# Path attention on one core: score products moved to the other half of the array and set between the keys' products, queries and H in 32x32 tiles, output projection packed

## The chip, the cores and the metric

One core of a Trainium2 chip runs the whole program. The metric is the device time in microseconds (us) of one execution. Three runs of the kernel before took 3199.73, 3212.51 and 3212.89 us; the median is 3212.51 us. All times below that are read from a trace come from one further execution under the profiler, which took 3214.47 us.

## The reference, cut to what matters

The program embeds 16 x 256 tokens (adaptive embedding, width 256), adds a causal "path attention" with 16 heads of width 16, and adds a mixture of 8 experts. The change touches the attention alone:

```python
w = w * jax.lax.rsqrt(jnp.sum(jnp.square(w), -1, keepdims=True) + EPS_NORM)
C = jnp.einsum('bhtd,bhsd->bhts', w, w) * beta[:, :, None, :]
L = jnp.where(tri_s, C, 0.0) + jnp.eye(T, dtype=x.dtype)
Rhs = jnp.where(tri_s, jnp.einsum('bhtd,bhjd->bhtj', w, k), 0.0)
A = jax.scipy.linalg.solve_triangular(L, Rhs, lower=True, unit_diagonal=True)
qw = jnp.where(tri, jnp.einsum('bhid,bhtd->bhit', q, w), 0.0)
S = jnp.einsum('bhid,bhjd->bhij', q, k) - jnp.einsum('bhit,bhtj->bhij', qw, beta[..., None] * A)
P = jax.nn.softmax(logits, axis=-1)
o = jnp.einsum('bhij,bhjd->bhid', P, v)
return o.transpose(0, 2, 1, 3).reshape(B, T, D) @ Wo
```

The kernel does not solve the 256 x 256 triangle. It walks over chunks of 32 tokens; for each it inverts the 32 x 32 triangle I + beta (w w^T) and carries the keys of all earlier chunks forward by a small matrix per head (H), so that a chunk's scores are products of corrected queries with corrected keys.

## The kernel before, in words

The attention is `attend`. It has 16 batches of 8 chunks (c = 0 to 7). One "slot" is one chunk; a loop of 8 iterations holds 2 batches, so 16 slots j. All 16 heads are handled together: 4 groups g of 4 heads, a head on 32 partitions. Each engine runs its own hand-written list of steps in each slot, and all order between engines is by counting semaphores (`after`).

In slot j TensorE (PE) does, in this order:
- `weights_T(j-1)` (L1183): transposes the weights of the chunk before; waits for ScalarE's exponentials.
- `solved(j+1)` (L1126), into the PSUM tile pB; waits until VectorE has emptied pB (`hat`).
- in c = 1 and 2 `gram_w_of(n+2, 0 or 1)` (L1100), into pA: the w w^T products of the batch after next.
- `scores(j)`: L1150 (against all keys so far, 32(c+1) columns), L1153 (own chunk), L1155 (mask), for two halves b of the groups, each half with its own semaphore.
- for c < 7 `keys_of(j)`: L1163 and L1166, the keys carried forward, with the same column counts.
- `gram_kq_of(j+2)` (L1112), into pA; `out_of` (L1198) in c = 1 and 5; `hats(j+1)` (L1135), the corrected queries and H, into pB; a second `weights_T`; `through_wo` (L1205), the output projection, in c = 2 and 6.

These matmuls are 64 x 64: head pair 0 reads partitions 0 to 63 and writes PSUM partitions 0 to 63, pair 1 the other half. So two of the four 64 x 64 quadrants of the array are used. An fp32 matmul shows as two MATMUL records in a trace.

VectorE (DVE) does for each slot `weighed(j+1)` (L1264, L1266), `peaks(j, 0)` and `peaks(j, 1)` (L1278, row maxima of the scores), `triangles(j+2)` (L1256, L1258), `hats(j+1)` (L1272, L1273). ScalarE (ACT) does the exponentials (L1422), `move_keys` (L1428), the copies of the transposes (L1442) and, in c = 1 and 2, the copy of the w grams (L1412, signal `copied_w`).

Beside this runs the inversion of the 32 x 32 triangles, one triangle per lane (partition), on GpSimd (POOL) and VectorE. Its steps for batch n+2 begin in slot c = 6: POOL scales the lanes (L993), which waits for the DMAs `lane_M` and `lane_beta`; then DVE does `lane_solve` u = 6 down to 0 (L1310, L1313) in c = 6 and 7. The step u = 6 waits for L993, and it stands ahead of `peaks(j)` in DVE's list. Then follow for the same batch, one slot number later counted as n+1: POOL L1009 and DVE L1323, L1320 in c = 7 and 0, POOL L1020 (two halves) in c = 0 and 1, DVE L1328 (`lane_left`, two halves) in c = 2, POOL L1030 (two halves) after it, DVE L1333 (`lane_right`, two halves) in c = 3, signal `l_done`. In POOL's list the copy `own_keys_of(4)` (L988), without which `scores(4)` can't start, stands behind both L1030.

SyncE (SP) issues every DMA of the stage in one queue: `store_grams` (L849), `load_w` (L838, L840), `store_inverses` (L861), `load_lanes` (L853, and 16 small loads L857), `load_inverses` (L865), values (L869), features (L830 to L834). The lanes of L993 are the grams of the same batch n+2, stored by L849 and read back by L853.

Of the kernel before, what the change touches and what calls it, by code (L numbers as in the profile page):

```python
# [692 lines left out]
def attend(nc, sems, loaded, consts, F_d, tm_d, n_d, x_d, h_d, wo, h2_d):  # L693
# [9 lines left out]

    NP2 = 2
# [3 lines left out]
    with ExitStack() as ctx:  # L708
# [43 lines left out]
        T2 = sb("T2", [P, 4 * NG, HP])  # L752
        OT = sb("OT", [P, NG, P])
        hres = sb("hres", [P, NP2, NA, D])
        h2s = sb("h2s", [P, NA, D])
        wo_s = sb("wo_s", [P, NG, D])
# [13 lines left out]
        vps = pB[:, 0:NG * 64].rearrange("p (g n) -> p g n", g=NG)  # L770
        hps = pB[:].rearrange("p (g z h n) -> p g z h n", g=NG, z=2, h=HH)
# [25 lines left out]
        NCLEAR, NREADY, NPADDED = 9, 18, 4  # L797
# [20 lines left out]
        def _(sp):  # L818
# [27 lines left out]
            def store_grams(it, n):  # L846

                for h in range(HG):
                    sp.dma_start(lanes_of(n_d, it, n).rearrange("(h l) (t s) -> h t l s", h=HG, s=CH)[h],  # L849
                                 NPs[r4(h)].rearrange("p c g a s -> p (c g a) s")).then_inc(n_out.sem, 16)  # L850
# [40 lines left out]
            for h in range(HG):  # L891
                signal = loaded if h == 0 else wo_in
                sp.dma_start(wo_s[r4(h, DH)], wo.rearrange("(g h e) n -> h e g n", g=NG, h=HG)[h]).then_inc(signal.sem, 16)
# [13 lines left out]
            with sp.Fori(0, B // 2) as it:  # L907
                for n in range(-1, 5):
                    ahead[n] = (it * 2 + (n + B)) % B
                for n in range(2):  # L910
                    after(sp, it, copied_w, 2 * (n + 2) + 1)
# [16 lines left out]
                    after(sp, it, gram_kq, NCH * n + NCH - 1)  # L928
# [13 lines left out]
        def _(pool):  # L942
# [9 lines left out]
            pool.memset(wo_s[:], 0.0).then_inc(consts.sem, 1)  # L952
# [22 lines left out]
            pool.memset(T2[:], 0.0).then_inc(cleared.sem, 1)  # L975
# [65 lines left out]
            def normalise(it, i):  # L1041
                after(pool, it, sums, i)
                after(pool, it, ot, i - 1)
                pool.tensor_tensor(out=T2[:, :, 0:DH], in0=T1[:, :, 0:DH], in1=rec[:].unsqueeze(2).broadcast_to([P, 4 * NG, DH]),
                                   op=ALU.mult).then_inc(scaled.sem, 1)
# [40 lines left out]
        def _(pe):  # L1086
            mm = nc.tensor.matmul

            def gram_w_of(it, n, a):

                if a == 0:
                    after(pe, it, w1_in, n)
                after(pe, it, copied_w, 2 * n + a - 1)
                gate(pe, pe_passed)
                for q in range(4):
                    t = slice(CH * q, CH * (q + 1))
                    for g in range(NG):
                        at = CH * (NG * q + g)
                        for i in range(2):
                            last = mm(pA[pair(i), at:at + CH], Fwb[pair(i), g, a, q, :, :], Fw[pair(i), g, a, t], start=True, stop=True)  # L1100
                last.then_inc(gram_w.sem, 1)

            def gram_kq_of(it, e):
                n, c, a, q = chunk(e)
                t = slice(CH * q, CH * (q + 1))
                if c == 0:
                    after(pe, it, f_in, n)
                after(pe, it, rw, e - 1)
                gate(pe, pe_passed)
                for g in range(NG):  # L1110
                    for i in range(2):
                        last = mm(gkq[pair(i), g, :].rearrange("p (b m t) -> p b m t", b=2, m=2), Wb[pair(i), n % 2, g, a, q, :, :],  # L1112
                                  Fs[pair(i), n % 2, g, a, :, t].rearrange("p m (b t) -> p b m t", b=2), start=True, stop=True)
                last.then_inc(gram_kq.sem, 1)

            def solved(it, e):
# [4 lines left out]
                after(pe, it, hat, e - 1)  # L1121
# [7 lines left out]
            def hats(it, e):  # L1129
# [3 lines left out]
                for g in range(NG):  # L1133
                    for i in range(2):
# [4 lines left out]
            def scores(it, e):  # L1139
                n, c, a, q = chunk(e)  # L1140
                w = CH * (c + 1)
                after(pe, it, hat, e)
                after(pe, it, own_keys, e)
                after(pe, it, moved, 7 * n + c - 1)
                for b in range(2):
                    after(pe, it, weight[b], e - 1)
                    gate(pe, pe_passed)
                    for g in (2 * b, 2 * b + 1):
                        for i in range(2):
                            mm(pS[pair(i), b, g % 2, 0:w], Qh[pair(i), e % 2, g, :, :], KS[pair(i), e % 2, g, 0:w], start=(g % 2 == 0), stop=False)  # L1150
                    for g in (2 * b, 2 * b + 1):
                        for i in range(2):
                            mm(pS[pair(i), b, g % 2, w - CH:w].rearrange("p (b t) -> p b t", b=2), UZ[pair(i), e % 2, g, 0, :, :], RW[pair(i), e % 4, g, 0:2, DH:CH],  # L1153
                               start=False, stop=False)
                    last = mm(pS[:, b, :, w - CH:w], identb[:], future[:], start=False, stop=True)  # L1155
                    last.then_inc(score[b].sem, 1)

            def keys_of(it, e):
                n, c, a, q = chunk(e)
                w = CH * (c + 1)  # L1160
                for g in range(NG):
                    for i in range(2):
# [998 lines left out]
```

## Time and profile before

| | us |
|---|---|
| runs (median of 3) | 3212.51 |
| the profiled execution | 3214.47 |
| its span, first to last instruction | 3212.7 |
| PE busy in the span | 2802.5 |
| DVE, POOL, ACT busy | 1368.2, 1227.3, 985.6 |
| attention: 16 batches, first to last `solved` | 554.0 to 1680.2 |

The span has an embedding part up to about 550 us, the attention up to about 1690 us, then routing and the experts. "Busy" counts the time in which at least one record of a group runs. A line of an engine in order of time gives its start, its length, the engine, the line of the kernel, the operation, out<-in with sizes and the count merged, and in brackets the idle time before it and what ended it. A row of a stretch (its first and last us) gives its length, then for PE, PE's weight loads, DVE, ACT and POOL the busy time with the count of records, then the mean granted TensorE clock (1 is full), the DMA share and GB/s. A row of a group gives busy us in all and the mean ns of one behind the first bar.

### The profile page before, as it was taken

To read this page: it belongs to the slowest core of one execution; us is meant where nothing else is said; L and a number is where in the kernel's file an instruction comes from. 1 tells how busy PE (TensorE), PEld (TensorE's weight loads), DVE (VectorE), ACT (ScalarE), POOL (GpSimd) and SP (SyncE) were. 2 spreads that over 40 slices of the span, in tenths; PEclk is the share of its full clock that TensorE was granted. 3 is DMA by queue.
4 is the path that set the end of the run, shared out by engine and by line. 5 is a ranking of instruction groups with operands and counts; after the bars stand their busy time and mean duration, and the time that the engine had idled before them with its cause. 6 is when DMAs were issued, how large, how long until landed. Compare 5 with 4: busy or idle time off the path is not lost. (4 is left out here: it accounts for less than half of the span.)

```text
span 3212.7 us, 79591 instructions
## 1 busy us (share of the span) xinstructions
PE 2802.5 (87%) x26946; PEld 2248.2 (70%) x26947; DVE 1368.2 (43%) x3762; ACT 985.6 (31%) x1940; POOL 1227.3 (38%) x1315
## 2 busy tenths in 40 slices
PE   5878752899999988999996999799999999999996
PEld 3555541787777777878775777677777777777775
DVE  3665552545555555555553444422222222222221
ACT  3656530333333333333333333312222122222221
POOL 4444444433433344343332333333333333333332
PEclk9888875989889898898988888899999999999998
DMA  2333344333434443343444232211111111111112
GB/s 50 111 91 101 92 117 96 75 75 79 86 86 88 89 91 75 75 92 87 85 96 115 90 98 86 89 31 32 32 32 33 33 33 33 33 33 33 33 33 75
DMA packets 435326, 225.73 MB, mean 70 GB/s; under 512 B 284891, under 2 KB 417456, under 8 KB 433026
## 3 DMA queue, kind: packets, MB, share of 16 engines
q1 hardware_dynamic: 399554, 180.35, 22.5%
q0 software_dynamic: 35584, 42.43, 8.5%
q8 instruction: 172, 2.82, 0.4%
q14 instruction: 16, 0.13, 0.0%
HBM read 138.94 MB, written 87.95 MB: 71 GB/s over the span
## 5 line engine op out<-in xcount | busy, mean ns | idle before, releaser
L1976 PE MATMUL pD<-W,hT 114*128 x1620 | 374.4, 381 | 6.2 <-DVE hT L2032 6.2
L1976 PEld LDWEIGHTS pD<-W,hT 114*128 114x128 f32 x1620 | 309.5, 191 | 68.0 <-issue 6.4
L1959 PE MATMUL pH<-W,xT 128*128 x1080 | 333.7, 451 | 1.3 <-ACT xT L2059 1.3
L1959 PE MATMUL pV<-W,xT 128*128 x1080 | 332.1, 450 | 0.0
L2064 ACT ACTIVATE sl<-pH 128x682 f32<-128x682 f32 x135 | 99.8, 739 | 616.6 <-PE pH L1959 616.6
L1959 PEld LDWEIGHTS pH<-W,xT 128*128 128x128 f32 x1080 | 205.5, 190 | 88.7 <-issue 3.4
L1422 ACT ACTIVATE Ps<-pS,nm 128x224 f32<-128x224 f32 (+7 forms) x512 | 161.5, 378 | 310.8 <-DVE nm L1278 309.8
L1959 PEld LDWEIGHTS pV<-W,xT 128*128 128x128 f32 x1080 | 194.6, 190 | 78.4
L1928 POOL DMA_INDIRECT sum_scratch<-y,sidx x135 | 214.9, 1592 | 71.1 <-issue 71.1
L1442 ACT ACTIVATE PT<-pT 128x512 f32<-128x512 f32 (+1 forms) x194 | 115.3, 595 | 373.6 <-PE pT L1183 373.6
L2032 DVE COPY hT<-pT 114x256 f32<-114x256 f32 x135 | 57.3, 425 | 342.7 <-PE pT L1968 342.7
L2027 DVE TENSOR_TENSOR g<-sl,pV 128x682 f32<-128x682 f32 x135 | 116.9, 866 | 201.6 <-PE pV L1959 201.6
L1183 PE MATMUL pT<-ident,Ps 128*128 128x128 f32 (+3 forms) x776 | 133.8, 300 | 78.2 <-ACT PT L1442 46.4
L1150 PE MATMUL pS<-KS,Qh 64*64 64x32 f32 (+7 forms) x2048 | 188.9, 305 | 1.3 <-issue 1.3
L1919 POOL TENSOR_TENSOR step<-zero 128x1 f32<-128x1 f32 x137 | 26.4, 193 | 386.5 <-DMA sum_scratch<-y,sidx 372.4
L1645 PE MATMUL pU<-xT,W12s 128*114 128x256 f32 x768 | 171.9, 385 | 0.0
L237 POOL DMA_INDIRECT E<-in_emb,idx x152 | 145.9, 960 | 53.7 <-issue 53.5
L1183 PEld LDWEIGHTS pT<-ident,Ps 128*128 128x128 f32 (+3 forms) x776 | 83.9, 134 | 114.3 <-issue 94.4
L1920 POOL DMA_INDIRECT xs<-xn_scratch,gidx x137 | 136.1, 994 | 71.1 <-issue 70.1
L1645 PEld LDWEIGHTS pU<-xT,W12s 128*114 128x114 f32 x768 | 137.4, 181 | 28.4
L1278 DVE TENSOR_REDUCE nm<-pS 128x2 f32<-128x64 f32 (+7 forms) x256 | 111.9, 453 | 100.7 <-PE pS L1155 100.0
L1126 PE MATMUL pB<-RW,Xb 64*64 64x64 f32 x2064 | 96.1, 237 | 56.6 <-issue 40.3
(274 smaller groups left out, 5450.0 us busy)
## 6 DMA issues: line engine op xcount, KB each, us to landing
heads_scratch<-FT SPq DMA_DIRECT2D x16, 1536.0 KB, 5.1
Fs<-heads_scratch SPq DMA_DIRECT2D x36, 512.0 KB, 5.0
W<-in_w SPq DMA_DIRECT2D x16, 684.0 KB
Fw<-heads_scratch SPq DMA_DIRECT2D x19, 512.0 KB, 5.0
Qb<-heads_scratch SPq DMA_DIRECT2D x72, 128.0 KB, 4.8
Wb<-heads_scratch SPq DMA_DIRECT2D x72, 128.0 KB, 4.5
xt_scratch<-NPs SPq DMA_DIRECT2D x72, 128.0 KB, 2.6
lane_M<-xt_scratch SPq DMA_DIRECT2D x18, 512.0 KB, 4.0
```

Of the source, the lines that this page charges most:

```text
L237: pool.indirect_dma_start(out=E[:, a, EO[i]:EO[i] + EW[i]], out_offset=None, in_=emb[i], in_offset=bass.IndirectOffsetOnAxis(ap=idx[:, a, ...
L1150: mm(pS[pair(i), b, g % 2, 0:w], Qh[pair(i), e % 2, g, :, :], KS[pair(i), e % 2, g, 0:w], start=(g % 2 == 0), stop=False)
L1183: last = pe.transpose(pT[0:w, g, :], Ps[:, e % 2, g, P * second:P * second + w], ident3[:])
L1278: dve.tensor_reduce(out=nm[:, e % 2, 2 * b:2 * b + 2], in_=pS[:, b, :, 0:CH * (c + 1)], axis=X, op=ALU.max, negate=True).then_inc(peak[b]. ...
L1422: last = act.activation(Ps[:, e % 2, g, 0:CH * (c + 1)], pS[:, b, g % 2, 0:CH * (c + 1)], ACT.Exp, bias=nm[:, e % 2, g:g + 1])
L1442: act.activation(dst[:, :, :, q, :].rearrange("p g h t -> p (g h) t"), pT[0:w].rearrange("p g (h t) -> p (g h) t", t=CH), ACT.Copy).then_i ...
L1645: last = mm(pU[0:HT, t % 4, m, :], W12s[:, c, m, t * HT:(t + 1) * HT], xT[:, c, :], start=(c == 0), stop=(c == KC - 1))
L1920: pool.indirect_dma_start(out=xs[:], out_offset=None, in_=xn_d, in_offset=bass.IndirectOffsetOnAxis(ap=gidx[:], axis=0)).then_inc(gathered ...
L1928: pool.indirect_dma_start(out=acc_d, out_offset=bass.IndirectOffsetOnAxis(ap=sidx[:], axis=0), in_=y[:], in_offset=None, compute_op=ALU.ad ...
L1959: last = mm(bank[:, i, 0:HH], xT[:, c, :], W12[:, DS(e, 1), c, m, i * HH:(i + 1) * HH].rearrange("p o n -> p (o n)"), start=(c == 0), stop ...
L1976: last = mm(pD[:, 0:D], hT[:, t, :], W3[:, DS(e, 1), t, :].rearrange("p o n -> p (o n)"), start=(t == 0), stop=(t == NHT - 1))
L2027: dve.tensor_tensor(g[:, 0:HF].rearrange("p (i n) -> p i n", i=2), sl[:], pV[:, :, 0:HH], ALU.mult).then_inc(hidden.sem, 1)
```

## The change

- `scores` and `keys_of` become one function. The scores of head pair i leave on the other half of the PSUM partitions (`pair(1 - i)`), and each scores' matmul is followed by the keys' matmul of the same pair and group. Everything that later reads the scores' heads swaps them back (`h ^ 2`).
- `hats` in 32 x 32 tiles: 4 heads each, 64 columns wide.
- `out` and the projection: the normalised output is packed by pairs of groups, so that `through_wo` has 2 matmuls and not 4. `solved` writes to pA, the w grams to pO.
- The w grams of batch n+2 are taken in c = 0 and 4 (before: c = 1 and 2), between the products of `gram_kq`. ScalarE's copy of them moves with them.
- PE's order within a slot is now scores and keys, `hats(j+1)`, `out_of`, grams; DVE's `hats` comes right behind `peaks`; `lane_left(1)` and several `lane_solve` steps go behind `triangles`.
- SP's list in each batch is reordered.

```diff
@@ SP
                 for n in range(2):
+                    store_half(it, n - 1, 1)
+                    after(sp, it, l_done, 2 * (n + 1) + 1)
+                    gate(sp, sp_passed)
+                    store_inverses(it, n + 1)
                     after(sp, it, copied_w, 2 * (n + 2) + 1)
                     gate(sp, sp_passed)
                     store_grams(it, n + 2)
                     load_w(it, n + 3)
-                    store_half(it, n - 1, 1)
-                    after(sp, it, l_done, 2 * (n + 1) + 1)
+                    after(sp, it, x_out, n + 1)
                     gate(sp, sp_passed)
-                    store_inverses(it, n + 1)
+                    load_inverses(it, n + 1)
                     after(sp, it, n_out, n + 2)
                     gate(sp, sp_passed)
                     load_lanes(it, n + 2)
-                    after(sp, it, x_out, n + 1)
-                    gate(sp, sp_passed)
-                    load_inverses(it, n + 1)
                     after(sp, it, va_in, n)
...
@@ PE
-                    for i in range(2):
-                        last = mm(pB[pair(i), P * g:P * g + 112], RW[pair(i), e % 4, g, 2:4, :],
-                                  UZ[pair(i), e % 2, g].rearrange("p z h n -> p (z h n)")[:, 0:112], start=True, stop=True)
+                    for h in range(HG):
+                        last = mm(hps[r4(h), g, h % 2], RW[r4(h), e % 4, g, 2 + h % 2, :], UZ[r4(h), e % 2, g, :, h % 2, :], start=True, stop=True)
...
-                            mm(pS[pair(i), b, g % 2, 0:w], Qh[pair(i), e % 2, g, :, :], KS[pair(i), e % 2, g, 0:w], start=(g % 2 == 0), stop=False)
+                            mm(pS[pair(1 - i), b, g % 2, 0:w], Qh[pair(i), e % 2, g, :, :], KS[pair(i), e % 2, g, 0:w], start=(g % 2 == 0), stop=False)
+                            if carry:
+                                mm(pK[pair(i), b, g % 2, 0:w], Hb[pair(i), e % 2, g, :, :], KS[pair(i), e % 2, g, 0:w], start=(g % 2 == 0), stop=False)
...
-                for g in range(NG):
-                    last = mm(pO[:, 0:D], OT[:, g, :], wo_s[:, g, :], start=(g == 0), stop=(g == NG - 1))
+                for x in range(2):
+                    last = mm(pO[:, 0:D], OT[:, x, :], wo_s[:, x, :], start=(x == 0), stop=(x == 1))
...
                     weights_T(it, j - 1, 0)
                     solved(it, j + 1)
-                    if c in (1, 2):
-                        gram_w_of(it, n + 2, c - 1)
-                    scores(it, j)
-                    if c < NCH - 1:
-                        keys_of(it, j)
...
-                    gram_kq_of(it, j + 2)
+                    scores_and_keys(it, j)
+                    hats(it, j + 1)
                     if c == 1:
                         out_of(it, 2 * n - 1)
                     elif c == 5:
                         out_of(it, 2 * n)
-                    hats(it, j + 1)
+                    if c in (0, 4):
+                        grams_of(it, j + 2, n + 2, c // 4)
+                    else:
+                        grams_of(it, j + 2)
@@ DVE
                     peaks(it, j, 0)
                     peaks(it, j, 1)
+                    hats(it, j + 1)
...
-                    if c == 2:
-                        lane_left(it, n + 1, 1)
...
                     triangles(it, j + 2)
...
-                    hats(it, j + 1)
-                    if c == 3:
+                    if c == 2:
+                        lane_left(it, n + 1, 1)
+                    elif c == 3:
                         lane_right(it, n + 1, 1)
@@ ACT
                     weights_T(it, j - 1, 0)
-                    if c in (1, 2):
-                        grams_of(it, n + 2, c - 1)
                     weigh(it, j, 0)
                     weigh(it, j, 1)
                     if c < NCH - 1:
                         move_keys(it, j)
+                    if c in (0, 4):
+                        grams_of(it, n + 2, c // 4)
```

SP's queue for one batch, in the kernel before (xt_scratch and lane_M are the grams going out and coming back as lanes, bx_scratch and Xb the inverses):

```order
L849 DMA xt_scratch<-NPs 32x32x32
...
L838 DMA Fw<-heads_scratch 128x8x128
L840 DMA Fwb<-heads_scratch 16x32x32
...
L877 DMA h_scratch<-h2s 128x256
...
L861 DMA bx_scratch<-lane_X 128x1024
...
L853 DMA lane_M<-xt_scratch 128x1024
...
L857 DMA lane_beta<-heads_scratch 8x32
...
L865 DMA Xb<-bx_scratch 32x32x32
```

And in the changed kernel, where L852 is the grams' store, L841 and L843 the loads of w, L856 and L860 the lanes:

```order
L880 DMA h_scratch<-h2s 128x256
...
L864 DMA bx_scratch<-lane_X 128x1024
...
L852 DMA xt_scratch<-NPs 32x32x32
...
L841 DMA Fw<-heads_scratch 128x8x128
L843 DMA Fwb<-heads_scratch 16x32x32
...
L868 DMA Xb<-bx_scratch 32x32x32
...
L856 DMA lane_M<-xt_scratch 128x1024
...
L860 DMA lane_beta<-heads_scratch 8x32
```

The grams' store now stands behind the inverses' store, and the lanes' loads stand behind the grams' store, the loads of w and the inverses' loads.

PE in slot c = 1 of the kernel before, from `solved` to `weights_T`:

```order
L1126 MATMUL pB<-RW,Xb 64x64 x8
L690 ISA x2
L1100 MATMUL pA<-Fw,Fwb 64x32 x32
L690 REGISTER_ALU
L1150 MATMUL pS<-KS,Qh 64x64 x4
L1153 MATMUL pS<-RW,UZ 64x32 x4
L1155 MATMUL pS<-future,identb 128x2x32
...
L1163 MATMUL pK<-KS,Hb 64x64 x8
L1166 MATMUL pK<-RW,UZ 64x32 x8
L690 REGISTER_ALU
L1112 MATMUL pA<-Fs,Wb 64x64 x8
L690 REGISTER_ALU
```

PE of the changed kernel in c = 0 and the start of c = 1 (L1168 and L1174 scores, L1170 and L1176 keys, L1153 `hats`, L1108 and L1101 the two kinds of grams, L1194 `weights_T`):

```order
L1168 MATMUL pS<-KS,Qh 64x32
L1170 MATMUL pK<-KS,Hb 64x32
...
L1174 MATMUL pS<-RW,UZ 64x32
L1176 MATMUL pK<-RW,UZ 64x32
L1179 MATMUL pS<-future,identb 128x2x32
L1153 MATMUL pB<-UZ,RW 32x64 x16
...
L1108 MATMUL pA<-Fs,Wb 64x64 x2
L1101 MATMUL pO<-Fw,Fwb 64x32 x8
...
L1194 MATMUL pT<-ident,Ps 128x128 x4
```

The keys' products stand between the scores' ones, `hats` comes before the grams, and the w grams (32 matmuls) have moved to c = 0, and likewise from c = 2 to c = 4.

## Rows read from the trace of the kernel before

**Rows 1.** The line of `solved` (min/median/max ns, first and last start), and one batch's stretch.

```profile
L1126 PE MATMUL pB<-RW,Xb x2064: 217/219/368, 554.0 to 1680.2; 64*64 64x64 f32 x188
...
1120.60:1189.60 69.00, 61.83 (x1171) 53.95 (x1170) 38.25 (x94) 23.78 (x54) 28.12 (x20) 0.93 0.42 86
```

**Rows 2.** PE in order of time, slot c = 3 (128 columns of keys).

```profile
1158.58 0.60 PE L1183 MATMUL pT<-ident,Ps 128*96 128x128 f32 x4
1159.11 0.68 PE L1126 MATMUL pB<-RW,Xb 64*64 64x64 f32 x16
1159.62 0.61 PE L1150 MATMUL pS<-KS,Qh 64*64 64x128 f32 x8
1160.06 0.37 PE L1153 MATMUL pS<-RW,UZ 64*64 64x32 f32 x8
...
1161.42 1.09 PE L1163 MATMUL pK<-KS,Hb 64*64 64x128 f32 x16
...
1162.78 0.66 PE L1112 MATMUL pA<-Fs,Wb 64*64 64x64 f32 x16
1163.28 0.94 PE L1135 MATMUL pB<-UZ,RW 64*64 64x112 f32 x16
```

**Rows 3.** PE in order of time, slots c = 0 to 2 of the same batch.

```profile
1130.39 1.09 PE L1183 MATMUL pT<-ident,Ps 128*128 128x128 f32 x4 [4.58 <-issue]
...
1141.13 0.68 PE L1126 MATMUL pB<-RW,Xb 64*64 64x64 f32 x16
...
1146.44 1.96 PE L1198 MATMUL pO<-PT,va 128*32 128x128 f32 x64
...
1150.27 0.68 PE L1126 MATMUL pB<-RW,Xb 64*64 64x64 f32 x16 [0.40 <-DVE Hb L1273]
1150.76 2.04 PE L1100 MATMUL pA<-Fw,Fwb 64*64 64x32 f32 x64
...
1156.75 1.99 PE L1205 MATMUL pO<-wo_s,OT 128*128 128x256 f32 x8
```

**Rows 4.** POOL in order of time: lane scaling, then the later products.

```profile
1110.76 1.91 POOL L993 TENSOR_TENSOR lane_M<-lane_M,lane_beta 128x1024 f32<-128x1024 f32 x1
...
1156.50 2.86 POOL L1030 TENSOR_TENSOR lane_prod_B<-lane_X,lane_A 128x1024 f32<-128x1024 f32 x1 [5.93 <-DVE lane_A L1328]
1159.31 5.56 POOL L1030 TENSOR_TENSOR lane_prod_A<-lane_X,lane_A 128x2048 f32<-128x2048 f32 x1
```

**Rows 5.** DVE in order of time, from slot c = 6 on.

```profile
1115.18 0.70 DVE L1290 STREAM_TRANSPOSE OT<-T 128x512 f32<-128x512 f32 x1
...
1123.89 0.69 DVE L1278 TENSOR_REDUCE nm<-pS 128x2 f32<-128x512 f32 x1 [0.66 <-PE pS L1155]
...
1126.85 0.36 DVE L1313 TENSOR_REDUCE lane_X<-lane_prod_A 128x28 f32<-128x196 f32 x1
...
1164.90 2.29 DVE L1333 TENSOR_REDUCE lane_X<-lane_prod_A 128x128 f32<-128x2048 f32 x1
```

**Rows 6.** Groups by line: DVE's `triangles` and `hats`, ACT's copy of the grams.

```profile
L1258 DVE STREAM_TRANSPOSE RW<-Wb 128x256 f32<-128x256 f32 x130 | 56.4, 434 | 0.0
...
L1272 DVE TENSOR_TENSOR Qh<-pB,Qb 128x256 f32<-128x256 f32 x129 | 52.0, 403 | 6.8 <-PE pB L1135 6.8
...
L1273 DVE TENSOR_TENSOR Hb<-pB,eyeb 128x128 f32<-128x128 f32 x129 | 35.9, 278 | 0.0
...
L1412 ACT ACTIVATE NPs<-pA 128x512 f32<-128x512 f32 x36 | 21.5, 597 | 145.2 <-PE pA L1100 145.2
```

**Rows 7.** SP's DMA issues in order of time (start, length of the issuing).

```profile
1099.52 7.51 SPq L857 DMA_DIRECT2D lane_beta<-heads_scratch  x16
1107.26 3.16 SPq L865 DMA_DIRECT2D Xb<-bx_scratch  x4
...
1153.75 2.29 SPq L849 DMA_DIRECT2D xt_scratch<-NPs  x4
...
1157.01 2.92 SPq L840 DMA_DIRECT2D Fwb<-heads_scratch  x4
```

More of the change, by code:

```diff
@@ L1103, in gram_kq_of, with gram_w_of @@
-            def gram_kq_of(it, e):
+            def gram_w_of(n, a, q):
+                for g in range(NG):
+                    at = CH * (NG * q + g)
+                    for i in range(2):
+                        last = mm(pO[pair(1 - i), at:at + CH], Fwb[pair(i), g, a, q, :, :], Fw[pair(i), g, a, CH * q:CH * (q + 1)], start=True, stop=True)
+                return last
+            def gram_kq_of(e, g):
                 n, c, a, q = chunk(e)
                 t = slice(CH * q, CH * (q + 1))
-                if c == 0:
-                    after(pe, it, f_in, n)
-                after(pe, it, rw, e - 1)
+                for i in range(2):
+                    last = mm(gkq[pair(i), g, :].rearrange("p (b m t) -> p b m t", b=2, m=2), Wb[pair(i), n % 2, g, a, q, :, :],
+                              Fs[pair(i), n % 2, g, a, :, t].rearrange("p m (b t) -> p b m t", b=2), start=True, stop=True)
+                return last
@@ new lines, in grams_of @@
+            def grams_of(it, e, n=None, a=None):
+                if e is not None:
+                    if e % NCH == 0:
+                        after(pe, it, f_in, e // NCH)
+                    after(pe, it, rw, e - 1)
+                if n is not None:
+                    if a == 0:
+                        after(pe, it, w1_in, n)
+                    after(pe, it, copied_w, 2 * n + a - 1)
+                    if e is not None:
+                        after(pe, it, h2, 2 * (n - 2) + (-2 if a == 0 else -1))
@@ L1109, in gram_kq_of @@
                 gate(pe, pe_passed)
                 for g in range(NG):
[L1111 to L1114, printed above, removed]
+                    if e is not None:
+                        last = gram_kq_of(e, g)
@@ L1116, in solved @@
+                    if n is not None:
+                        last_w = gram_w_of(n, a, g)
+                if e is not None:
+                    last.then_inc(gram_kq.sem, 1)
+                if n is not None:
+                    last_w.then_inc(gram_w.sem, 1)
             def solved(it, e):
@@ L1151, in scores @@
                     for g in (2 * b, 2 * b + 1):
                         for i in range(2):
[L1153 to L1162, printed above, removed]
-                        mm(pK[pair(i), g // 2, g % 2, 0:w], Hb[pair(i), e % 2, g, :, :], KS[pair(i), e % 2, g, 0:w], start=(g % 2 == 0), stop=False)
-                for g in range(NG):
-                    for i in range(2):
-                        last = mm(pK[pair(i), g // 2, g % 2, w - CH:w].rearrange("p (b t) -> p b t", b=2), UZ[pair(i), e % 2, g, 1, :, :], RW[pair(i), e % 4, g, 0:2, DH:CH],
-                                  start=False, stop=(g % 2 == 1))
-                last.then_inc(keys.sem, 1)
+                            own = RW[pair(i), e % 4, g, 0:2, DH:CH]
@@ new lines, in scores_and_keys @@
+                            mm(pS[pair(1 - i), b, g % 2, w - CH:w].rearrange("p (b t) -> p b t", b=2), UZ[pair(i), e % 2, g, 0, :, :], own, start=False, stop=False)
+                            if carry:
+                                last = mm(pK[pair(i), b, g % 2, w - CH:w].rearrange("p (b t) -> p b t", b=2), UZ[pair(i), e % 2, g, 1, :, :], own, start=False, stop=(g % 2 == 1))
+                    if carry and b == 1:
+                        last.then_inc(keys.sem, 1)
+                    mm(pS[:, b, :, w - CH:w], identb[:], future[:], start=False, stop=True).then_inc(score[b].sem, 1)
@@ L1193, in out_of @@
                 after(pe, it, h2, i - 1)
+                if i < 2 * B - 1:
+                    after(pe, it, copied_w, i + 5)
                 for g in range(NG):
```

74 lines of the change are left out of this document (31 added, 43 removed).

## The prediction

> **What bounds the kernel now.** I read the page first. PE is busy for most of the span, but the change touches only the attention, so I read that stage by itself. It is 128 steps of `solved` between 554.0 and 1680.2 us [rows 1]: 1126.2 us, or 70.4 us a batch. In one batch of 69.0 us PE is busy for 61.8, ACT for 23.8, POOL for 28.1, DVE for 38.3 [rows 1]. So PE looks like the bound. The order of time inside a batch shows a second loop, which is not visible in busy times, and I walk round it with four marks:
>
> - X: the lanes of batch n+2 are scaled, 1110.76 + 1.91 = 1112.67 [rows 4]. DVE's first `lane_solve` needs this, and every maximum of slot c = 6 stands behind that step.
> - Z: the last `lane_solve`, 1126.85 + 0.36 = 1127.21 [rows 5].
> - S2: `solved` in slot c = 2, 1150.27 [rows 3].
> - The next X, one batch (69.0) after the first: 1181.7.
>
> The legs are X to Z 14.5, Z to S2 23.1, S2 to X 31.4: together 69.0. In the last leg POOL multiplies from 1156.50 to 1164.87 [rows 4] and only behind that, in its list, copies the own keys that `scores(4)` needs; DVE ends its `lane_right` at 1164.90 + 2.29 = 1167.19 [rows 5], and then SP may store the inverses and issue the lanes' loads. In the batch shown, these loads take 7.51 us for the 16 small ones, ending at 1107.03 [rows 7], and POOL starts scaling at 1110.76. So at most 3.7 us lie between the last issue and the scaling. This chain already runs close to the slots.
>
> **The change, part by part.**
>
> PE's own work falls. In slot c = 3 the keys' products take 1162.78 - 1161.42 = 1.36 us, the scores' 1161.42 - 1159.62 = 1.80 [rows 2]. Two 64 x 64 quadrants run at once now: 8 records of 128 columns need 1160.06 - 1159.62 = 0.44 us, 55 ns each, while 4 full-array records of 128 columns need 1159.11 - 1158.58 = 0.53 us, 132 ns each [rows 2]. Four column tiles of 32 run at once in L1198: 64 records in 1.96 us, 31 ns each for the same 128 columns [rows 3]. So I expect four quadrants to overlap as well, and the keys to cost nothing beside the scores. c = 3 is the middle of the seven slots with keys: 7 x 1.36 = 9.5 us a batch. `hats`: 0.94 us [rows 2] becomes about 0.5 (four tiles at once, 64 columns and not 112), less one more change of tile shape. `through_wo` halves: 1.99 to 1.0 [rows 3], twice a batch. The `gram_kq` products (0.5, rows 2) hide beside the w grams in two slots. PE loses about 9.5 + 2 + 2 + 1 = 14 us of work a batch. Were PE the only bound, that would be -230 us.
>
> It is not, since the reordered queues lengthen the lanes' loop. I sum its legs anew, at full clock, then add what the clock may take.
>
> S2 to C, where C is the end of ACT's second copy of w grams. Before, `lane_left` ended just before 1156.50, 6.2 us after S2. Now `hats` (0.40 + 0.28) and `triangles` (two instructions, 0.43 each) stand ahead of its second half [rows 6]: 7.7. POOL's pair of products then takes 1164.87 - 1156.50 = 8.4: 16.1. Meanwhile scores(4) waits for the own keys behind them. `lane_right` on DVE takes 2.3: 18.4. Behind it in DVE's list stands `weighed(5)`, about as long as `hats`, 0.7: 19.1. PE does `hats(5)`, 0.6, then the w grams, which have moved from c = 2 to c = 4, 2.0 [rows 3]; ACT copies them, 0.6 [rows 6]: C = S2 + 22.4. Before, this copy was over 3 us after S2 and nobody waited for it.
>
> C to X. SP's queue waits for C, and behind that wait stand now: grams' store and loads of w, from 1153.75 to 1157.01 + 2.92 = 1159.93, 6.2 us; the inverses' loads, 3.2; the lane matrix and the 16 small loads, 0.6 + 7.5 [rows 7]. With 0.4 between them 17.9. The landing isn't shown for the small loads; it is between 0 and the 3.7 us above, and I take 2.6. The scaling is 1.9 [rows 4]. Together 22.4. Lanes can't be read before they are stored, so no part of the grams' store is avoidable, but the loads of w and of the inverses are merely in the way.
>
> So S2 to X is 44.8 in place of 31.4: 13.4 us more. Nothing covers it: the slots c = 4, 5 and 6 would bring DVE to its `lane_solve` at about S2 + 30, and there DVE waits some 15 us with the maxima of c = 6 behind it, for these ACT, and for ACT PE.
>
> X to Z. PE has then done its products of c = 6. By DVE: before, from X to the end of the transposing of the output 1115.88 - 1112.67 = 3.2 [rows 5], in which DVE had some waits for PE; now no wait but `hats` within, so again 3.2. Then PE: `through_wo` 0.9, transposes 0.53, `solved` 0.6, scores of c = 7 (1.80 plus 128 more columns in each half, 0.44 each: 2.7): X + 7.9. From the second maximum to Z the same steps as before follow, 1127.21 - 1123.89 = 3.3: X + 11.3. PE has idled some 15 us before, and where it idled 4.58 us at the loop's end its next transposes took 1.09 us and not 0.60 [rows 2, 3]: 1.2 in place of 2.4 GHz. If all of PE's part runs so, the leg is 15.9. I take 13.8.
>
> Z to S2. From Z to the `solved` of c = 1 it was 1141.13 - 1127.21 = 13.9, made of POOL and DVE lane steps, ACT and the half clock; w grams come in there, keys go out; I leave 13.9 after a loop's end and take 12.3 in the other batch. Slot c = 1 was 1150.27 - 1141.13 = 9.1 [rows 3]; it loses the w grams 1.9, the keys 0.9 and 0.6 of `hats` and its wait: 5.7. With 0.3 for the clock, 19.1 on the mean.
>
> Clock in the leg S2 to C: PE will idle some 3 us before the transposes of c = 3, so `hats` and the grams may run at half speed, up to 3 more. I take 1.2: 23.6.
>
> The sum: 13.8 + 19.1 + 23.6 + 22.4 = 78.9 us a batch against 70.4: +8.5, times 16: +136. Against the profiled execution, 3214.5 + 136 = 3350.5; the median of the runs lies 2 us lower: 3348.
>
> At one place a rule speaks against the change. The two head pairs of one scores' product start on different row halves and write the same PSUM tile pS, and the row above shows them at 55 ns a record against 132 alone, so two row tiles do share it [rows 2]. The Trainium skill, "TensorEngine Tiling (Array Packing)", section "Gotcha 1: PSUM Pressure", says that different row tiles cannot use the same PSUM bank at once. By that rule the pairs before would already run one by one, which the row contradicts; the 32 x 32 tiles of `hats`, all in pB, would take four times as long.
>
> **The rivals.**
>
> Quadrants that share rows or columns don't overlap. No row has two tiles with the same rows but for full height, so this is open. The keys' 0.9 to 1.4 us come back in c = 0, 1 and 4, `hats` costs up to 1.3 more at three places of the loop; about 5 us a batch, of which the idle times hide a part; I add 4: +12.5 x 16 = +200, 3412.
>
> The clock stays up through all the idling: 11.3 + 18.6 + 22.4 + 22.4 = 74.7, +4.3 x 16 = +69: 3281.
>
> The other side, faster: the lanes don't decide. Its place is SP's queue behind `copied_w`. It decides from the point at which X comes before S2 + 30, so if C were earlier than S2 + 7.6. For it speaks that in the kernel before the same loads were in time, by a little; against it that the w grams now stand behind POOL's 8.4 us and three loads more. The batch would be X to Z 11.3, Z to S2 19.1, S2 to X 30.5: 61, -9.4 x 16 = -150: 3062.
>
> A mix in which the loop gets as much from PE as it loses in the queue: within 16 us of before.
>
> **How the numbers follow.** The forecast 0.56; clock up 0.16; no overlap 0.14; faster 0.11; a mix 0.03. A difference below 0.5% (16 us) can't be told from none. So faster 0.11, same 0.03, slower 0.86. The ends of the legs at full clock give 3281 and a landing of 0 takes 2.6 x 16 = 42 more: 3240; at half clock 15.9 + 19.8 + 25.4 + 22.4 = 83.5, +210: 3422, and without overlap and with the longest landing beyond 3450. I give 3255 to 3440; the faster case stays outside.
>
> **What would show it.** `lane_M` L998 on POOL should wait for the DMA lane_beta in each batch, some 10 to 15 us, and DVE's L1313 and L1278 behind it; the maxima of c = 6 should be late. PE's busy time in the stage should be some 150 us or more below before, its idle time higher, the granted clock lower. The keys' records should start within some 10 ns of the scores'. In the SP queue the lanes' loads should begin some 13 us after the grams' copy. It is wrong if L998 starts without a wait, if a batch takes under 70 us, or if the keys' products add to the scores' time.

## The result: 5.4% slower, and the profile after

The changed kernel takes 3383.88 us (median of 4 runs, 3381.73 to 3387.10), the kernel before 3212.70 beside it (4 runs, 3199.73 to 3219.37). The ratio is 1.0539, with an interval of 1.0504 to 1.0573. The prediction was 3348 (3255 to 3440). The profiled execution of the changed kernel took 3387.1 us.

From the page of the changed kernel: span, busy time by engine, and in 40 slices PE's busy tenths and granted clock.

```profile
span 3385.4 us, 83483 instructions
PE 2679.3 (79%) x28878; PEld 2110.4 (62%) x28879; DVE 1363.3 (40%) x3763; ACT 974.4 (29%) x1940; POOL 1230.8 (36%) x1348
PE   5787834766766666667676699979999999999996
PEclk9989866777777777777767888889999999999998
```

PE works 123 us less than before (2802.5) and the span is 173 us longer. The 6s and 7s in the PE row, where before stood 8s and 9s, are the attention; outside it the span is 2078 us, and was 2087. The waits in the attention show why. Here are those of the changed kernel from 556 to 1860 us (engine, what it was about to do, what it waited for, us in all, times, longest):

```profile
ACT Ps L1430 <- DVE nm L1287: 710.2, 192, 18.4
DVE lane_prod_A L1319 <- POOL lane_M L998: 239.9, 16, 16.1
PE pO L1218 <- DVE OT L1299: 229.5, 32, 15.5
POOL lane_M L998 <- DMA lane_beta<-heads_scratch: 214.3, 16, 14.6
```

Then the kernel before, over the whole execution: its L993 and all the time that POOL sat idle before it.

```profile
L993 POOL TENSOR_TENSOR lane_M<-lane_M,lane_beta x18: 1909/1912/1914, 506.1 to 1669.9; 128x1024 f32<-128x1024 f32 x18
  DMA lane_beta<-heads_scratch: 24.1, 1
```

In each of the 16 batches of the changed kernel POOL waits 13.4 us for the small loads, DVE 15.0 us for POOL, and behind DVE wait the maxima, ACT and PE. Before, POOL waited for these loads once, ahead of the very first L993 at 506.1 us, and never in the attention's loop. One batch of the changed kernel, in order of time (S2 is 1227.35 on PE; C is the end of ACT's copy, 1252.20; X is the end of L998, 1276.70; Z is 1290.67; the next S2 is 1310.16):

```profile
1227.35 0.59 PE L1144 MATMUL pA<-RW,Xb 64*64 64x64 f32 x13 [0.41 <-DVE RW L1267]
1234.14 2.84 POOL L1035 TENSOR_TENSOR lane_prod_B<-lane_X,lane_A 128x1024 f32<-128x1024 f32 x1 [4.89 <-DVE lane_A L1337]
1236.93 5.48 POOL L1035 TENSOR_TENSOR lane_prod_A<-lane_X,lane_A 128x2048 f32<-128x2048 f32 x1
1242.45 2.29 DVE L1342 TENSOR_REDUCE lane_X<-lane_prod_A 128x128 f32<-128x2048 f32 x1 [2.34 <-POOL lane_prod_A L1035]
1251.60 0.60 ACT L1420 ACTIVATE NPs<-pO 128x512 f32<-128x512 f32 x1 [2.79 <-PE pO L1101]
1252.50 2.27 SPq L852 DMA_DIRECT2D xt_scratch<-NPs  x4
1255.01 0.64 SPq L841 DMA_DIRECT2D Fw<-heads_scratch  x1
1255.76 5.60 SPq L843 DMA_DIRECT2D Fwb<-heads_scratch  x4
1261.63 3.77 SPq L868 DMA_DIRECT2D Xb<-bx_scratch  x4
1265.65 0.51 SPq L856 DMA_DIRECT2D lane_M<-xt_scratch  x1
1266.36 7.34 SPq L860 DMA_DIRECT2D lane_beta<-heads_scratch  x16
1274.79 1.91 POOL L998 TENSOR_TENSOR lane_M<-lane_M,lane_beta 128x1024 f32<-128x1024 f32 x1 [13.28 <-DMA lane_beta<-heads_scratch]
1276.82 0.17 DVE L1319 TENSOR_TENSOR lane_prod_A<-lane_X,lane_M 128x4 f32<-128x4 f32 x1 [14.87 <-POOL lane_M L998]
1279.83 2.07 PE L1218 MATMUL pO<-wo_s,OT 128*128 128x256 f32 x4 [13.61 <-DVE OT L1299]
1290.31 0.36 DVE L1322 TENSOR_REDUCE lane_X<-lane_prod_A 128x28 f32<-128x196 f32 x1
```

Between 1252.50 and 1273.70 the SP queue issues with pauses of at most 0.3 us, and the loads on which the batch depends are its last. The same legs as in the prediction, my own reading of the trace over 12 batches each (mean us):

| | S2 to C | C to X | X to Z | Z to S2 | batch |
|---|---|---|---|---|---|
| before | 3.2 | 28.2 | 14.6 | 24.4 | 70.3 |
| predicted | 23.6 | 22.4 | 13.8 | 19.1 | 78.9 |
| after | 23.2 | 23.8 | 13.8 | 20.5 | 81.4 (78.2 to 84.0) |

11.1 us a batch by 16 are 178, and the two profiled executions differ by 172.6 (3387.1 - 3214.5). The windows of the attention (length; PE, weight loads, DVE, ACT, POOL; clock; DMA share; GB/s), before and then after:

```profile
554.00:1680.00 1126.00, 1018.43 (x18642) 887.35 (x18644) 607.98 (x1478) 363.85 (x850) 449.49 (x320) 0.89 0.40 83
```
```profile
553.00:1860.00 1307.00, 902.75 (x20646) 755.50 (x20642) 603.86 (x1486) 354.03 (x854) 452.60 (x352) 0.75 0.36 73
```

PE's busy time fell by 115.7 us, while its clock fell from 0.89 to 0.75; its idle time rose from 108 to 404. What PE saved, and more, it now stands idle, and the waits above lead to the lanes' loads.

### The profile page after: what moved, and what is told of

Read it like the earlier page. It is cut to its first block and busy times, and to the rows that moved or that the text cites. A ratio compares the mean times of both kernels' runs of the same rounds, so it can differ in the third digit from the quotient of the medians.

```text
span 3385.4 us, 83483 instructions
## 1 busy us (share of the span) xinstructions
PE 2679.3 (79%) x28878; PEld 2110.4 (62%) x28879; DVE 1363.3 (40%) x3763; ACT 974.4 (29%) x1940; POOL 1230.8 (36%) x1348
## 5 line engine op out<-in xcount | busy, mean ns | idle before, releaser
L1168 PE MATMUL pS<-KS,Qh 64*64 64x32 f32 (+7 forms) x2048 | 239.3, 349 | 26.9 <-POOL KS L993 26.9
L1218 PE MATMUL pO<-wo_s,OT 128*128 128x256 f32 x132 | 55.1, 559 | 231.9 <-DVE OT L1299 231.9
L1194 PE MATMUL pT<-ident,Ps 128*128 128x128 f32 (+3 forms) x776 | 153.3, 332 | 80.5 <-ACT PT L1450 31.8
L1170 PE MATMUL pK<-KS,Hb 64*64 64x128 f32 (+6 forms) x1792 | 184.2, 331 | 0.7 <-issue 0.7
L1218 PEld LDWEIGHTS pO<-wo_s,OT 128*128 128x128 f32 x132 | 31.3, 262 | 243.6 <-DVE OT L1299 239.6
L1168 PEld LDWEIGHTS pS<-KS,Qh 64*64 64x64 f32 x2048 | 148.3, 163 | 44.0 <-issue 32.0
L1194 PEld LDWEIGHTS pT<-ident,Ps 128*128 128x128 f32 (+3 forms) x776 | 96.8, 150 | 112.6 <-issue 100.3
```

The lines of the kernel that those rows point to most:

```text
L1168: mm(pS[pair(1 - i), b, g % 2, 0:w], Qh[pair(i), e % 2, g, :, :], KS[pair(i), e % 2, g, 0:w], start=(g % 2 == 0), stop=False)
L1170: mm(pK[pair(i), b, g % 2, 0:w], Hb[pair(i), e % 2, g, :, :], KS[pair(i), e % 2, g, 0:w], start=(g % 2 == 0), stop=False)
L1194: last = pe.transpose(pT[0:w, g, :], Ps[:, e % 2, g, P * second:P * second + w], ident3[:])
```

## Experiments

All ten compute the whole reference. Each ratio is to the kernel before, run beside it; its median was 3212.5 us beside runs 1 to 4, 3216.8 beside 5 to 8 and 3209.8 beside 9 and 10, so a few us between runs of different groups mean nothing. Where an edit speaks of the SP list, it is the order of these blocks: (a) `store_inverses` behind the wait for `l_done`, (b) `store_grams` and `load_w` behind the wait for `copied_w`, (c) `load_inverses` behind `x_out`, (d) `load_lanes` behind `n_out`. Before, their order is b, a, d, c; after, a, b, c, d.

**1. After, with the lanes' loads ahead** (order a, store of b, d, loads of w, c).

```diff
                     store_grams(it, n + 2)
+                    after(sp, it, n_out, n + 2)
+                    gate(sp, sp_passed)
+                    load_lanes(it, n + 2)
                     load_w(it, n + 3)
                     after(sp, it, x_out, n + 1)
                     gate(sp, sp_passed)
                     load_inverses(it, n + 1)
-                    after(sp, it, n_out, n + 2)
-                    gate(sp, sp_passed)
-                    load_lanes(it, n + 2)
```

> The changed kernel, but in SP's queue the lanes' loads follow the grams' store directly; the loads of w and of the inverses go behind them. Theory (the lanes' loop through SP's queue sets the batch): from the grams' copy to the scaled lanes 24.5 us becomes 0.3 + 2.3 + 2.9 landing + 8.1 + 1.1 + 1.9 = 16.7, 7.8 less, and DVE still waits some 7 us there, so all of it shows: 16 x 7.8 = 125 us less, about 3260. Rival (the half clock or the new order on PE and DVE is the cause, the queue only happens to be waited for): within 30 us of 3384.

Measured: 3329.55 us, ratio 1.0368 (1.0330 to 1.0405): 54 us less than the changed kernel, where I expected 125. The leg C to X did what it should, 23.8 to 17.2, and a batch only went from 81.4 to 77.6, because X to Z grew from 13.8 to 16.5. Two rows of the waits, 556 to 1670, say where it went:

```profile
DVE lane_prod_A L1319 <- POOL lane_M L998: 116.2, 14, 9.6
PE pA L1144 <- DMA Xb<-bx_scratch: 28.8, 14, 2.8
```

The wait for the lanes fell to 8.3 us a batch, and now PE waits 2.1 us a batch for the inverses, which stand last in the queue. Moving one load ahead handed a part of its wait on to the load behind it.

**2. The kernel before with the new SP order alone** (a, b, c, d; everything else as before).

```diff
-                    after(sp, it, copied_w, 2 * (n + 2) + 1)
-                    gate(sp, sp_passed)
-                    store_grams(it, n + 2)
-                    load_w(it, n + 3)
                     after(sp, it, l_done, 2 * (n + 1) + 1)
                     gate(sp, sp_passed)
                     store_inverses(it, n + 1)
-                    after(sp, it, n_out, n + 2)
+                    after(sp, it, copied_w, 2 * (n + 2) + 1)
                     gate(sp, sp_passed)
-                    load_lanes(it, n + 2)
+                    store_grams(it, n + 2)
+                    load_w(it, n + 3)
                     after(sp, it, x_out, n + 1)
                     gate(sp, sp_passed)
                     load_inverses(it, n + 1)
+                    after(sp, it, n_out, n + 2)
+                    gate(sp, sp_passed)
+                    load_lanes(it, n + 2)
```

> The kernel before with nothing but SP's list taken from the changed kernel. Theory: the inverses are ready 16.9 us after the start of slot c=2; then 0.7 + grams 2.3 + w 3.7 + inverses 3.4 + lanes 8.1 + landing 1.1 + scaling 1.9 = 21.2: X comes 38.1 us after S2 and not 31.4, so +6.7 a batch, +107 in all, about 3320. Rival (the queue's order is harmless, the later copy of the grams is all): within 16 us of 3213.

Measured: 3364.19 us, 1.0492 (1.0447 to 1.0536): +152, where I expected +107. No matmul was changed. Its waits, and the SP queue of one batch:

```profile
DVE lane_prod_A L1310 <- POOL lane_M L993: 140.2, 14, 12.0
```
```profile
1159.37 0.35 SPq L861 DMA_DIRECT2D bx_scratch<-lane_X  x1
1160.06 3.05 SPq L849 DMA_DIRECT2D xt_scratch<-NPs  x4
1163.37 1.17 SPq L838 DMA_DIRECT2D Fw<-heads_scratch  x1
1164.63 2.92 SPq L840 DMA_DIRECT2D Fwb<-heads_scratch  x4
1167.79 5.47 SPq L865 DMA_DIRECT2D Xb<-bx_scratch  x4
1173.50 0.44 SPq L853 DMA_DIRECT2D lane_M<-xt_scratch  x1
1174.13 7.32 SPq L857 DMA_DIRECT2D lane_beta<-heads_scratch  x16
```

The grams were copied early as ever (S2 + 3.2), but their store waits in the queue behind the inverses, which are ready only after `lane_right`: C to X rises from 28.2 to 38.3 us. The order of one queue, on the kernel before, costs nearly as much as the whole change. It does so by another way than in the changed kernel, where the grams are copied at S2 + 23.2, after the inverses are ready (`lane_right` ends at S2 + 17.4).

**3. After with the old SP order** (b, a, d, c). The diff is the reverse of the one above, on the changed kernel.

> The changed kernel with SP's list of the kernel before; the w grams stay in c = 0 and 4. Theory: only the inverses' loads (3.8 and their gaps) leave the way from the copy to the lanes, the store of the inverses comes in (0.5): about 3.8 less a batch, 60 in all, about 3323. Rival (the queue's order is the whole loss): about 3213 or below.

Measured: 3342.59 us, 1.0408 (1.0367 to 1.0449): only 41 us back of 171, and 60 were expected. The rival, that the queue's order is the whole loss, is refuted. The wait for the lanes is still 160.9 / 14 = 11.5 us a batch:

```profile
DVE lane_prod_A L1319 <- POOL lane_M L998: 160.9, 14, 13.8
```

Since the second half of the w grams is multiplied in slot 4, behind POOL's products, C stays at S2 + 23.6. The change thus delays the lanes in two ways, each nearly sufficient, and they cover each other: the late grams under the old order cost 130 us, net of what PE saves, the new order with early grams 152 with nothing saved, and both 171.

**4. As 3, with the second half of the w grams in slot 3.** The edit is the same on PE and on ACT:

```diff
-                    if c in (0, 4):
-                        grams_of(it, j + 2, n + 2, c // 4)
+                    if c in (0, 3):
+                        grams_of(it, j + 2, n + 2, c // 3)
```

> As the run before this one, and the second half of the w grams goes from c = 4 to c = 3 on PE and ACT (the output tile they share is free from the start of c = 3). Theory: the copy ends some 14 us after S2 and not 24.8, ahead of the inverses; lanes scaled at S2 + 34, batch 34 + 12.5 + 19 = 65.5 against 70.4 of the kernel before: about -80 us, 3133, faster than the kernel before since the saved PE work counts at last. Rival (the new products on PE save nothing, or the half clock eats it): 3213 or above.

Measured: 3185.55 us, 0.9911 (0.9874 to 0.9947): 157 us less than in 3, and 27 us faster than before, where I expected 80. S2 to C falls from 23.6 to 13.5, C to X stays (20.7 and 21.3), a batch takes 69.0 and not 65.5. Some of the wait is left, 4.6 us a batch:

```profile
DVE lane_prod_A L1319 <- POOL lane_M L998: 74.0, 16, 6.2
```

**5. As 4, with the 16 small loads at the head of SP's list for the batch.** They read the betas from `heads_scratch`, not the grams, so they need only a free buffer:

```diff
+                    after(sp, it, l_scaled, n + 1)
+                    gate(sp, sp_passed)
+                    load_betas(it, n + 2)
                     after(sp, it, copied_w, 2 * (n + 2) + 1)
```

> As e4_grams_c3_old_queue, and the 16 small loads of beta, which need no gram, go to the head of SP's list for the batch. Theory (in e4 DVE still waits 74 us in all, 4.6 a batch, for the scaled lanes): that wait goes and nothing else moves: about 74 us less than e4, 3112. Rival (another step is as late, the own keys behind POOL's products or the half clock): within 25 us of e4's 3186.

Measured: 3142.53 us, 0.9759 (0.9720 to 0.9798): 43 us less than in 4, where 74 were expected. A batch takes 65.9 us; the wait is 1.5 us a batch:

```profile
DVE lane_prod_A L1326 <- POOL lane_M L1005: 24.0, 16, 1.6
```

So the same matmuls as in the changed kernel, with SP's list in another order and the second half of the w grams one slot earlier, are 241 us faster than the changed kernel.

**6. As 5, with scores and keys on the same quadrants as before** (scores written to `pair(i)` and not `pair(1 - i)`, so both products of a pair use one quadrant; what reads the heads of the scores is put back with it).

```diff
-                            mm(pS[pair(1 - i), b, g % 2, 0:w], Qh[pair(i), e % 2, g, :, :], KS[pair(i), e % 2, g, 0:w], start=(g % 2 == 0), stop=False)
+                            mm(pS[pair(i), b, g % 2, 0:w], Qh[pair(i), e % 2, g, :, :], KS[pair(i), e % 2, g, 0:w], start=(g % 2 == 0), stop=False)
```

> e5 with the scores back on their own half of the partitions: scores and keys of a pair then share a quadrant, two quadrants in all, same order of instructions. Theory (four quadrants at once make the keys free): the 9.5 us of keys a batch come back on PE, of which waits hide some 3 to 4 in c = 0, 3 and 4: +5.5 a batch, about +90 over e5, 3200. Rival (the order, not the quadrants, gave the gain): within 16 us of e5.

Measured: 3206.99 us, 0.9969 (0.9943 to 0.9995): 64 us more than 5, where I expected 90. The busy time of the whole executions, of 5 and then of 6, shows PE busy 113 us longer (the attention ends some 60 us later in 6, so a window of fixed length would hold more of what follows it in 5):

```profile
PE 2644.8 (84%) x28878; PEld 2080.2 (66%) x28879; DVE 1359.1 (43%) x3763; ACT 971.8 (31%) x1940; POOL 1232.4 (39%) x1348
```
```profile
PE 2758.0 (86%) x28878; PEld 2202.1 (69%) x28879; DVE 1363.1 (43%) x3763; ACT 976.1 (30%) x1940; POOL 1230.1 (38%) x1348
```

**7. The kernel before with the small loads early.** The edit of 5, on the kernel before.

> The kernel before with the small loads of beta at the head of SP's list. Theory: there DVE waits for no scaled lanes, so nothing: within 16 us of 3213. Rival (the queue held the kernel before as well): 30 us or more faster.

Measured: 3211.04 us, 0.9985 (0.9955 to 1.0016). No difference, as expected: where the lanes are in time, sooner gains nothing.

**8. The kernel before with scores and keys on four quadrants alone** (merged and alternating, with SP's list, grams and `hats` as before).

```diff
-                            mm(pS[pair(i), b, g % 2, 0:w], Qh[pair(i), e % 2, g, :, :], KS[pair(i), e % 2, g, 0:w], start=(g % 2 == 0), stop=False)
+                            mm(pS[pair(1 - i), b, g % 2, 0:w], Qh[pair(i), e % 2, g, :, :], KS[pair(i), e % 2, g, 0:w], start=(g % 2 == 0), stop=False)
+                            if carry:
+                                mm(pK[pair(i), b, g % 2, 0:w], Hb[pair(i), e % 2, g, :, :], KS[pair(i), e % 2, g, 0:w], start=(g % 2 == 0), stop=False)
...
-                    scores(it, j)
-                    if c < NCH - 1:
-                        keys_of(it, j)
+                    scores_and_keys(it, j)
```

> The kernel before with only the merged scores and keys on four quadrants, the order of everything else and SP's list as before. Theory: keys are free beside the scores; of 9.5 us a batch the lanes' loop hides about 4: c = 6 gives 2.0, c = 1 0.9, c = 2 to 5 2.7 until SP's loads bind: -5.6 a batch, -90, 3123. Rival (the gain on PE is hidden by the lanes' loop here too): within 25 us of 3213.

Measured: 3163.15 us, 0.9844 (0.9798 to 0.9890): -54 us, 60% of what I expected. A batch goes from 70.3 to 67.1, of which X to Z gives 2.5 (14.6 to 12.1). PE's busy time falls by 114 us (2802.5 to 2688.3). POOL now waits a little for the small loads, which it never did in the attention of the kernel before:

```profile
POOL lane_M L993 <- DMA lane_beta<-heads_scratch: 5.0, 5, 1.8
```

This run changes the order of the products and the quadrants together; run 6 changes the quadrants alone.

**9. As 5, with the second half of `lane_left` ahead of `triangles` on DVE.**

```diff
+                    if c == 2:
+                        lane_left(it, n + 1, 1)
...
-                    if c == 2:
-                        lane_left(it, n + 1, 1)
-                    elif c == 3:
+                    if c == 3:
```

> e5 with the second half of lane_left ahead of triangles on DVE, as in the kernel before. Theory (in the leg from S2 the scores of c = 4 still wait for the own keys behind POOL's pair of products, and that pair starts when lane_left ends): X comes up to 0.85 us earlier in each batch, about -10 us against e5, 3132. Rival (PE's slots bind there by now, and triangles later makes PE wait): no change or up to 10 us slower.

Measured: 3127.66 us, 0.9727 (0.9688 to 0.9766). It is the fastest of all by its median, 2.7% under the kernel before, but its interval overlaps that of 5, so the move of `lane_left` isn't shown to gain anything.

**10. As 5, with `hats` in 64 x 64 tiles of 112 columns, as before** (and the layout of pB and DVE's reading of it to match).

```diff
-                    for h in range(HG):
-                        last = mm(hps[r4(h), g, h % 2], RW[r4(h), e % 4, g, 2 + h % 2, :], UZ[r4(h), e % 2, g, :, h % 2, :], start=True, stop=True)
+                    for i in range(2):
+                        last = mm(pB[pair(i), P * g:P * g + 112], RW[pair(i), e % 4, g, 2:4, :],
+                                  UZ[pair(i), e % 2, g].rearrange("p z h n -> p (z h n)")[:, 0:112], start=True, stop=True)
```

> e5 with hats in 64 x 64 tiles, 112 columns, as in the kernel before. Theory: hats takes 0.94 us and not about 0.6, and there is one change of tile shape less (0.1): +0.25 us in the slots where PE binds, six of eight, 1.5 a batch, about +24 against e5, 3167. Rival (the waits hide hats): within 16 us of e5.

Measured: 3138.79 us, 0.9779 (0.9749 to 0.9809), against 3142.53 for 5. I expected +24; the rival, within 16 us of 5, is what came. PE's groups of `hats`, of 5 and then of 10 (busy us, mean ns | idle before):

```profile
L1160 PE MATMUL pB<-UZ,RW 32*32 32x64 f32 x4128 | 101.2, 239 | 53.5 <-DVE UZ L1282 29.3 <-issue 24.1
```
```profile
L1160 PE MATMUL pB<-UZ,RW 64*64 64x112 f32 x2064 | 154.9, 296 | 37.2 <-DVE UZ L1283 29.5 <-issue 7.8
```

The group itself is 54 us shorter with the small tiles, and 16 of that come back as idle time before it. But PE's busy time as a whole is 20 us longer with them, 2644.8 us in run 5 against 2625.2 in run 10, since other groups take longer. The products of weights and values, the same in both, show it, again 5 and then 10:

```profile
L1218 PE MATMUL pO<-PT,va 128*32 128x128 f32 x1600 | 72.3, 339 | 7.0 <-issue 7.0
```
```profile
L1219 PE MATMUL pO<-PT,va 128*32 128x128 f32 x1600 | 57.2, 287 | 10.8 <-issue 10.8
```

The mean granted clock of the stage is lower with the small tiles (0.82 against 0.87, rows further down). Why, no run shows. By the time of the kernel they are worth nothing here.

## Why the prediction was right, and where it wasn't

**The mechanism.** The prediction had the lanes' loop as the new bound, in the SP queue behind `copied_w`. The waits, the queue's rows and runs 2 to 5 show it: putting the queue's order alone into the kernel before costs 152 us, and taking both delays out of the changed kernel gives 198 us (run 4), with the small loads ahead 241 (run 5). In the batch shown, the lanes' loads begin 1265.65 - 1252.20 = 13.4 us after the grams' copy, where about 13 were forecast, and L998 waits 13.4 a batch, where 10 to 15 were. The time alone would not have told: the rival without overlap said 3412, 28 us off, and the forecast 3348, 36 us off. The rows of PE's own work, below, decide between them.

**S2 to C**, forecast 23.6, measured 23.2. `lane_left`, POOL's pair, `lane_right`, PE and the copy follow one another as summed, and POOL's two products took 8.27 us (1234.14 to 1242.41) against the 8.4 of [rows 4]. That the leg came out so close is luck: on the mean of the 12 batches `lane_right` ended at S2 + 17.4, 1.0 before the forecast, and from there to the copy it took 5.8 us, where 4.0 and 1.2 for the clock had been taken.

**C to X**, forecast 22.4, measured 23.8: this term was too small, and errors of opposite sign lie in it. On the mean of the 12 batches, the time from the first issue of the grams' store to the first of the inverses' loads was 7.5 us (forecast 6.2), from there to the lanes' loads 5.1 (3.2), those loads took 7.9 (8.1), and L998 began 1.1 after the last issue (2.6, the guessed landing). The 6.2 and the 3.2 each came from one batch of the kernel before [rows 7]; over 12 of its batches the store and the loads of w took 6.8, and in the changed kernel 7.3. The four loads of Fwb are the same in both (3.3 and 3.4 on the mean); the 5.60 of the batch shown is the longest in the changed kernel. The inverses' loads (Xb) did change. Right behind the loads of w they took 4.8 us in the changed kernel, 4.0 in run 1 and 4.7 in run 2; behind the small loads they took 2.8 in the kernel before, 2.2 in run 3 and 2.4 in run 4. One issue (min/median/max ns), in the changed kernel and then in run 4:

```profile
L868 SPq DMA_DIRECT2D Xb<-bx_scratch x68: 340/886/3110, 547.6 to 1836.0; - x68
```
```profile
L868 SPq DMA_DIRECT2D Xb<-bx_scratch x68: 333/424/2090, 551.4 to 1645.2; - x68
```

Why an issue takes longer there no run separates.

**X to Z**, forecast 13.8, measured 13.8. That this fits is luck too: the middle between full and half clock (11.3 and 15.9) was a choice. In the batch shown the stretch had clock 0.68:

```profile
1276.70:1290.70 14.00, 10.09 (x136) 7.58 (x138) 9.95 (x30) 5.99 (x13) 0.84 (x2) 0.68 0.68 141
1290.70:1310.20 19.50, 14.88 (x393) 12.68 (x387) 7.39 (x20) 4.71 (x15) 14.57 (x8) 0.74 0.13 31
```

**Z to S2**, forecast 19.1, measured 20.5, was also too small, and the error lies in slot c = 1. Up to its `solved` the leg took 12.5 us (13.1 taken); the slot itself took 8.0, where I had lowered the 9.1 of before to 5.7 for the grams, keys and `hats` that leave it. The 9.1 was itself one batch's: in 7 of 12 batches of the kernel before that slot took 13.6 to 14.9. I had taken 0.3 us for the clock, and the second row above shows 0.74 of full clock through this leg. That the clock is what is missing was not tested. Together the two short terms, less the 0.4 of the first leg, are 2.5 us a batch with rounding, 40 us in 16 batches: the 36 by which the median lies over the forecast.

**PE's own work.** The keys start with the scores, as expected. Slot c = 6 of the changed kernel:

```profile
1263.39 0.35 PE L1168 MATMUL pS<-KS,Qh 64*64 64x224 f32 x1
1263.40 0.35 PE L1170 MATMUL pK<-KS,Hb 64*64 64x224 f32 x1
1263.40 0.35 PE L1168 MATMUL pS<-KS,Qh 64*64 64x224 f32 x1
1263.41 0.35 PE L1170 MATMUL pK<-KS,Hb 64*64 64x224 f32 x1
1263.58 0.35 PE L1168 MATMUL pS<-KS,Qh 64*64 64x224 f32 x1
...
1264.41 0.65 PE L1153 MATMUL pB<-UZ,RW 32*32 32x64 f32 x32
```

Four start within 0.02 us and the next four 0.19 later, so all four quadrants run at once, and the rival in which they don't is refuted, by these rows and by runs 6 and 8. What failed is the size of what this saves. The keys were to take 9.5 us a batch off PE, 152 in all; PE's busy time fell by 113 (run 6 less run 5) and by 114 (the kernel before less run 8), and the kernel's time by 64 and 54 us. All parts together were summed to some 14 us a batch, 224 in all, and "some 150 or more" was written; PE's busy time in the stage fell by 115.7. The 2 us a batch for `hats` are one over-sized part: run 10 shows that neither PE's busy time as a whole nor the kernel's time gains from it. The lower clock in the stage (0.75 against 0.89) may be part of the difference; no run separates it.

**The Trainium skill's rule.** In the last row above, 32 records of `hats` take 0.65 us. They are four row tiles (32 partitions each), and all write pB. In the kernel before, 8 records of 128 columns in two quadrants took 0.44 us [rows 2], so 0.11 us for one by itself; 32 of half the width, one after the other, would be an estimated 32 x 0.055 = 1.8 us. The rule of "TensorEngine Tiling (Array Packing)", section "Gotcha 1: PSUM Pressure", by which different row tiles can't use one PSUM bank at the same time, is not what this trace shows: by this estimate close to three ran at a time.

**The faster rival** was not this kernel, as said. Its condition, C before S2 + 7.6, no run with the changed order on PE met. Runs 4 and 5 went part of the way: at C = S2 + 13.5 the batch fell to 69.0, and with the small loads ahead to 65.9. It had claimed 61, with an X to Z of 11.3 that no run had (12.1 was the shortest).

**The clock rival** can't be judged fully. The clock did not stay up (0.75 in the stage), but no run holds it while the queue is late, so what the clock costs in this kernel stays open. Run 5 had a mean clock of 0.82 in the window 553 to 1670 and run 10 had 0.87, at the same time of the kernel:

```profile
553.00:1670.00 1117.00, 900.92 (x20882) 751.51 (x20883) 626.57 (x1587) 370.20 (x882) 469.41 (x374) 0.82 0.44 93
```
```profile
553.00:1670.00 1117.00, 885.84 (x18819) 757.58 (x18820) 621.98 (x1579) 368.36 (x885) 468.55 (x373) 0.87 0.42 92
```

So between these two runs a mean clock that moved by 0.05 left no mark on the time.

## What to carry to other kernels

When a wait moves in a queue, list every instruction between it and the one that somebody needs, at its issue time, and ask when the next engine comes for it; here a copy that came some 20 us later in each batch and four DMA blocks in another order, which don't appear in any engine's busy time, outweighed a saving of 116 us on the busiest engine. Walk the loop across engines, with marks, before believing the busy shares, and when several moves go together, test the order of one queue by itself on the old kernel: it takes one run. Loads that need nothing from the late producer go ahead of the wait for it.

## What the hardware showed that I had not expected

- The time to issue the same four loads goes with what was issued just ahead: Xb took 2.8 us before, behind the small loads, and 4.8 after, behind the loads of w, on the mean of 12 batches. A single batch can mislead: Fwb took 2.92 in one batch before and 5.60 in one after, with means of 3.3 and 3.4.
- The new queue alone cost more than its parts summed to: in run 2 a batch took 80.1 us, +9.8, where +107 us in all, 6.7 a batch, was expected. The same two blocks were priced too low there: store and loads of w 7.5 us up to the next issue, where 6.0 were taken, and the inverses' loads 4.9, where 3.4 were.
- Four 64 x 64 quadrants run at once, with scores and keys each sharing the rows of one pair and the columns of the other: four records of 224 columns every 0.19 us. Yet it gave 54 to 64 us of the kernel's time, not 90.
